# Order of DRAM requests in the setup of an attention and expert kernel: bias copies and far rows behind the stores of blocks 0 and 1, zeros in rows of 1 KB

## The diff under test

The request for `bias_d` and the four for `far_d` become a function that SyncE calls after the stores of block 1 instead of ahead of the load of block 4 and the stores of block 0. The two requests that write zeros take rows of 256 elements (1 KB) instead of 128.

```diff
-            sp.wait_ge(bias_line_ready, 1)
-            sp.dma_start(bias_d[:, :, :], bias_line[:, :].unsqueeze(1).to_broadcast([HEADS, COPIES, GW])).then_inc(bias_stored, 16)
-
-            for c0, c1 in ((0, FAR_STEPS * FAR_BLK - FAR_BLK), (FAR_STEPS * FAR_BLK, FAR_LINE)):
-                gap = far_d[:, :, c0:c1].rearrange("h r (n c) -> (h r) n c", c=P)
-                sp.dma_start(gap, zeros[0:2 * HEADS, 0:P].unsqueeze(1).to_broadcast(list(gap.shape))).then_inc(far_stored, 16)
-            sp.wait_ge(far_ready, 2)
-            for part, src in enumerate((far_hi[:, :].bitcast(FP32), far_lo[:, :])):
-                far_cols = far_d[:, part, (FAR_STEPS - 1) * FAR_BLK:FAR_STEPS * FAR_BLK].rearrange("h (n c) -> h n c", c=P)
-                sp.dma_start(far_cols, src.unsqueeze(1).to_broadcast([HEADS, FAR_BLK // P, P])).then_inc(far_stored, 16)
+            def bias_and_far():
+                sp.wait_ge(bias_line_ready, 1)
+                sp.dma_start(bias_d[:, :, :], bias_line[:, :].unsqueeze(1).to_broadcast([HEADS, COPIES, GW])).then_inc(bias_stored, 16)
+
+                for c0, c1 in ((0, FAR_STEPS * FAR_BLK - FAR_BLK), (FAR_STEPS * FAR_BLK, FAR_LINE)):
+                    gap = far_d[:, :, c0:c1].rearrange("h r (n c) -> (h r) n c", c=EMBD)
+                    sp.dma_start(gap, zeros[0:2 * HEADS, 0:EMBD].unsqueeze(1).to_broadcast(list(gap.shape))).then_inc(far_stored, 16)
+                sp.wait_ge(far_ready, 2)
+                for part, src in enumerate((far_hi[:, :].bitcast(FP32), far_lo[:, :])):
+                    far_cols = far_d[:, part, (FAR_STEPS - 1) * FAR_BLK:FAR_STEPS * FAR_BLK].rearrange("h (n c) -> h n c", c=P)
+                    sp.dma_start(far_cols, src.unsqueeze(1).to_broadcast([HEADS, FAR_BLK // P, P])).then_inc(far_stored, 16)
+
             for t in range(QB + 1):
                 if t + X_BUFS < NBLK:
                     load_x(t + X_BUFS)
                 store_qkv(t, t % 2)
+                if t == 1:
+                    bias_and_far()
```

## The computation

```python
q, k, v = shape(x @ Wq + bq), shape(x @ Wk + bk), shape(x @ Wv + bv)   # x: (2, 2048, 256), 16 heads of 16
scores = einsum('bhqd,bhkd->bhqk', q * scale, k)
scores = scores + rel_bias[bucket(mem - ctx)].transpose(2, 0, 1)[None] * 8.0   # 32 buckets, far distances share one
x = layernorm(x + softmax(scores) @ v @ Wo + bo)
...
x = layernorm(x + geglu(x, w1s, w2s, w3s) + sum_e where(argmax(x @ Wg) == e, geglu(x, W1[e], W2[e], W3[e]), 0))
```

## The kernel as it stood

| | before |
|---|---|
| time, median of 3 | 1798.86 us (1796.16 to 1803.28) |
| profiled execution's own time | 1795.07 us |
| its span | 1793.2 us |
| PE busy | 1725.0 us, 96% |
| ACT busy | 1161.9 us, 65% |
| DVE busy | 656.5 us, 37% |
| POOL busy | 534.7 us, 30% |
| share of the chain of waits on PE | 92% |
| share of the chain on SPq, DMA | 1%, 1% |
| DMA queue q1 | 142992 packets, 142.48 MB |

### Profiler output for the unedited kernel

One profiled execution on the slowest core, in us unless ns is written; L12 is line 12 of the kernel. 1 busy time (PEld: TensorE's weight loads), 2 busy tenths in 40 slices (PEclk: granted clock), 3 DMA queues, 4 the chain that ended last, 5 costly groups with the idle time before them and its releaser, 6 DMA issues.

```text
span 1793.2 us, 33913 instructions
## 1 busy us (share of the span) xinstructions
PE 1725.0 (96%) x10895; PEld 961.7 (54%) x10896; DVE 656.5 (37%) x1508; ACT 1161.9 (65%) x1436; POOL 534.7 (30%) x597
## 2 busy tenths in 40 slices
PE   7969999999999999999999999999999999999995
PEld 6822222222222222222222248888888888888885
DVE  6832222222222222222222244444445344444442
ACT  3359999999999999999999952222222222222221
POOL 5335353343434352525200011000004223232332
PEclk9989999999999999999999999999999999999998
DMA  7998957656565758575623213000202386626310
GB/s 195 337 204 169 257 171 144 175 139 187 128 192 123 195 124 197 123 198 121 173 51 53 47 55 123 13 12 13 59 13 69 87 318 222 220 77 215 141 37 27
DMA packets 176772, 242.19 MB, mean 135 GB/s; under 512 B 84140, under 2 KB 113326, under 8 KB 172720
## 3 DMA queue, kind: packets, MB, share of 16 engines
q1 hardware_dynamic: 142992, 142.48, 30.7%
q0 software_dynamic: 26224, 93.72, 18.0%
q10 hardware_dynamic: 7504, 5.29, 1.2%
HBM read 150.50 MB, written 91.98 MB: 135 GB/s over the span
## 4 chain that ended last, share of the span: by engine, by line
PE 92%; ACT 2%; DVE 2%; issue 1%; SPq 1%; DMA 1%; ACTq 0%; POOL 0%; POOLq 0%; DVEq 0%
PE psum L1513 27%; PE psum L1497 23%; PE psum L1588 22%; PE psum L1599 10%; PE psum L1608 3%; ACT probs L943 2%; PE psum L1547 2%; PE psum L1422 2%; PE psum L1542 1%; PE psum L1552 1%; PE psum L1435 1%; PE psum L1576 0%; SPq L520 0%; DMA k_d<-k_lo 0%; SPq L516 0%
## 5 line engine op out<-in xcount | busy, mean ns | idle before, releaser
L943 ACT ACTIVATE probs<-psum 128x1024 f32<-128x1024 f32 x1024 | 941.9, 1132 | 29.2 <-DVE psum L1165 26.2
L1513 PE MATMUL psum<-probs,v_stack 128*32 128x512 f32 x4096 | 546.4, 605 | 0.0
L1497 PEld LDWEIGHTS psum<-q_stack,k_stack 64*128 64x128 f32 x2048 | 188.8, 184 | 550.7 <-ACT probs L943 543.0
L1497 PE MATMUL psum<-q_stack,k_stack 64*128 64x512 f32 x2048 | 457.5, 493 | 17.5 <-ACT probs L943 14.8
L1165 DVE TENSOR_TENSOR psum<-psum,band 128x256 f32<-128x256 f32 (+3 forms) x608 | 217.5, 359 | 682.5 <-PE psum L1497 669.9
L1588 PE MATMUL psum<-w_parts,xt_hi 128*128 (+1 forms) x1088 | 347.1, 400 | 7.1 <-DVE xt_lo L1231 2.4
L973 ACT ACTIVATE hidden<-psum 128x512 f32<-128x512 f32 x136 | 81.4, 599 | 325.6 <-PE psum L1588 325.6
L1588 PEld LDWEIGHTS psum<-w_parts,xt_hi 128*128 128x128 f32 x1088 | 202.0, 189 | 56.8 <-issue 15.9
L789 POOL TENSOR_TENSOR pre_hi<-pre_raw,one_col 128x512 fp32r<-128x512 f32 x96 | 99.8, 1040 | 400.5 <-DMA pre_raw<-in_L_ffn_W 394.9
L1588 PE MATMUL psum<-w_parts,xt_lo 128*128 (+1 forms) x544 | 214.3, 394 | 0.0
L1599 PE MATMUL psum<-w_parts,ht_hi 128*128 (+1 forms) x1088 | 201.4, 285 | 2.3 <-DVE s_rows L1248 2.3
(11 more groups left out here) (193 smaller groups left out, 1109.4 us busy)
## 6 DMA issues: line engine op xcount, KB each, us to landing
w_parts<-parts_d SPq DMA_DIRECT2D x16, 3072.0 KB, 16.7
pre_raw<-in_L_ffn_W POOLq DMA_DIRECT2D x24, 1024.0 KB, 17.6
parts_d<-pre_hi POOLq DMA_DIRECT2D x24, 1024.0 KB, 6.0
parts_d<-pre_lo POOLq DMA_DIRECT2D x24, 1024.0 KB, 9.9
k_stack<-k_d SPq DMA_DIRECT2D x64, 256.0 KB
q_stack<-q_d SPq DMA_DIRECT2D x64, 128.0 KB
k_stack<-k_d SPq DMA_DIRECT2D x64, 128.0 KB
k_stack<-far_d SPq DMA_DIRECT2D x64, 112.0 KB
```

What stands on the lines that cost most here:

```text
L943: nc.scalar.activation(probs[:, at:at + 2, :], score_buf[BUF[n]], ACT.Exp).then_inc(exp_done, 1)
L1497: last = mm(buf[:, slot, :], k_stack[par][group, kc * P:(kc + 1) * P], q_stack[par][group, at:at + BLK], start=True, stop=True)
L1513: last = mm(p_acc[b][VCOLS * qb:VCOLS * (qb + 1), :], v_stack[b][:, kc, :], probs[:, c % RING * QB + 2 * half + slot, :], start=kc == 0, s ...
```

## Timing with the edit

The kernel needs nearly the same time, 0.27% more.

| | before | after |
|---|---|---|
| median of 20 runs each, side by side | 1797.8 us (1793.88 to 1803.28) | 1803.2 us (1799.76 to 1807.94) |
| profiled execution's own time | 1795.07 us | 1803.0 us |
| its span | 1793.2 us | 1801.2 us |
| PE busy | 1725.0 us | 1727.4 us |
| packets on queue q1 | 142992 | 142576 |

The ratio after / before is 1.0027, 95% interval 1.0018 to 1.0035: 5.4 us slower, small but clear of noise. Lines after the new function stand four lines lower in the kernel (L1059 is now L1063, L1165 is L1169).

A forecast was written before the change was run, and what follows sets the result against it. TensorE was taken to pace the projection blocks, with DMA reaching that pace in one place. 1798.86 - 1.6 (block 2's wait) + 0.3 (block 4) = 1797.6 us; predicted 1797.5 us, range 1793 to 1802.

The forecast's parts named there:

- the 1.3 us gain of the sum: Whole kernel: 1.6 us off for block 2's wait and 0.3 us added at block 4, from 1798.86 to 1797.6 us.
- the account of the projection blocks: Projection blocks: TensorE sets the pace; DMA reaches it in one place, VectorE's wait for block 0's stores before block 2.
- The wait of 2.60 us ahead of block 2 goes, 1.6 us less on the path: Before block 2's cast: VectorE's 2.60 us idle for block 0's stores vanishes once these go first, 1.6 us less.
- Block 2's stores land at 63.3 us, 2.5 us late: Before block 4: bias copies requested at about 39 plus 24.35 us give 63.3; the cast would start at 60.8.
- Rows of 1 KB take 1 to 2 us off: Zero requests ahead of block 2's stores: half the zero descriptors, estimated to take 1 to 2 us off.
- So TensorE loses 0 to 0.5 us: At block 4: 2.5 us late, less 1 to 2 us for longer rows and 1 us slack, leaves 0 to 0.5 us.
- the slack of 1 us: VectorE in an undisturbed block waits 0.95 to 1.15 us for ScalarE, so about 1 us of a stall is covered.
- The bands and the far rows are read after block 7, and nothing later moves: After the projection blocks: bands and far rows are read only after block 7, so no later work shifts.
- The strongest way to the other side: Stores queue behind both bias copies and block 1's traffic, land at 66 to 67; blocks 4, 5 stall 4 us, about 1801 us.

## Looking back

### Why the prediction was wrong

I forecast no change that matters, 1797.5 us with a range of 1793 to 1802. Measured were 1803.2 us against 1797.8, 0.27% slower (0.18% to 0.35%): outside the range and the other way from the 1.3 us gain of the sum. The 0.27% lies within the 0.5% that I had given 0.94, but the sign and the account of the projection blocks were wrong.

**The main cause.** The bias copies (1152 KB) read 16 partitions and hold the DMA for about 11.5 us at about 102 GB/s. Requested first, at 18 us, they fall for the most part in a stretch in which no store is ready yet (DMA share 0.92 from 20 to 30 us; in the changed kernel the first store is requested at 25.39). Requested behind block 1's stores, at 39.59 us, they leave that stretch at 0.39 and push everything behind them on the one queue back: block 2's stores land at 65.75 us, VectorE waits 5.75 us for them, and the stack loads of the attention are requested at 89.49 us instead of 83.28. TensorE stands still for 4.88 us behind that wait, and its clock falls. With the bias copies put back in front and only the far rows left late, the kernel took 1795.72 us against 1796.78 (ratio 0.9990, 0.9982 to 0.9999), so the loss turned into a small gain. With only the bias copies late it took 1800.56 against 1796.78 (ratio 1.0017, 1.0003 to 1.0031), and VectorE waited 3.58 us at block 4.

**Point by point.**

- "The wait of 2.60 us ahead of block 2 goes, 1.6 us less on the path": right. VectorE no longer waits there, and TensorE is busy for all of 43 to 55 us (10.44 of 12 us before).
- "Block 2's stores land at 63.3 us, 2.5 us late": right in kind, too small. They landed at 65.75. The bias request went out at 39.59 instead of 39 (0.6 us); from it to the landing were 26.16 us instead of 24.35 (1.8 us), as the queue was still moving block 1's stores at 370 GB/s from 38 to 42 us and the bias copies landed 15.9 us after their request, whereas in the kernel before it was quiet when they came and they took 13.7; and VectorE was ready at 60.02 instead of 60.8 (0.8 us). Together with the 2.5 us that is the wait of 5.75.
- "Rows of 1 KB take 1 to 2 us off": wrong. With the long rows alone, in the old order, the same stretch took 24.47 us instead of 24.35, and the time was the same (ratio 1.0, 0.9989 to 1.0011). I had priced packets with no row behind the 1 to 2 us, but in that stretch the DMA moved 102 GB/s, the rate of the bias copies, with either row length.
- "So TensorE loses 0 to 0.5 us": this is the step that failed, through the two points above. It lost 4.88 us in one gap, VectorE's 5.75 us less 0.87 of slack; the slack of 1 us was about right.
- Missing from the sum: the clock. Behind that gap TensorE ran at about half speed (granted 0.55 from 66 to 70 us, so nearly all at 1.2 GHz), and 24 q and k matmuls took 7.95 us instead of 5.67. With 18 extra matmuls ahead of the gap, which cut it to 1.56 us, the clock stayed at full speed under the same DMA traffic (370 to 400 GB/s), and the kernel took 1800.49 us against 1797.89 (its interval overlaps that of the changed kernel, so the size rests on the trace). The Trainium skill ("TensorE: Matmul & The Clock Gate", section "What's actually happening") has the clock fall to 1.2 GHz after idleness; the trace agrees for this gap. The length of a gap alone did not decide it in these runs: with only the rows of zeros lengthened, the clock fell behind a gap of 2.57 us (granted 0.58 from 24 to 26 us and 0.56 from 26 to 28 us), and with only the bias copies late it stayed at full speed behind one of 2.71 us.
- "The bands and the far rows are read after block 7, and nothing later moves": wrong for the queue, and misread for the far rows, which the stack loads fetch after block 5's stores (requested at 87.01 us before). Their readers do not wait, but the stores of block 2 and the requests behind them moved by 3.8 to 8.0 us, those of the stack loads by 6.2. With the bias copies in two halves the wait ahead of block 4 was only 1.69 us, yet the kernel took 1802.03 against 1797.89: waits of 2.21 and 3.00 us came at blocks 6 and 7, and 2.8 of the 5.2 us by which its attention ended late were lost behind the first scores.
- The strongest way to the other side, stores landing at 66 to 67 us and a stall of 4 us for about 1801 us, was near to what happened (65.75 us, and a gap of 4.88), but for a stall at block 5, which did not come, and for the clock. I gave it no chance of its own: its 1801 us lay inside my range.

**The balance.** At the first scores the changed kernel is 5.10 us late. The gap is 4.88; the half clock is 7.95 - 5.67 = 2.28 for the q and k matmuls and 0.62 - 0.35 = 0.27 for the norm matmuls ahead of them; off go 1.56 for the old gap and 0.88 because the first blocks ran earlier (VectorE's xt_lo, the low part of x, of block 2 at 32.17 against 33.05 us). That makes 4.99; 0.1 us is not assigned. 5.6 us at the end of the attention and 5.4 us in the medians are the same loss.

**Left open.** One late start is explained: with only the rows of zeros lengthened, the clock fell behind the first gap, and the first scores came 1.25 us later than before. Why the first blocks of the other executions lie up to 1.1 us apart, and what decides whether a gap costs the clock, was not tried. With only the bias copies late, the one trace shows 0.8 of the 3.8 us by which the medians differ.

### What to carry to other kernels

A slow transfer on an ordered queue belongs where the queue would otherwise be idle, even if nobody needs it for a long time; compare the DMA share of the stretch that it leaves with that of the stretch that it enters, before asking who reads the data. Price such a transfer by its bytes over the rate that the trace shows for its few partitions, not by its packets, and charge its delay to every later request, not just to the next wait. A gap of some microseconds in a busy TensorE is to be charged with the slow matmuls behind it as well: here 4.88 us of gap brought 2.55 us more (2.28 and 0.27). Shorter gaps did so in one trace (1.3 us more behind 2.57 us) and not in others (2.71 and 1.56 us).

### What the runs showed of the hardware

The rate of the bias copies did not depend on where they stood: 102 GB/s at 20 to 30 us before, and 110 to 112 GB/s from 43 to 55 us in the changed kernel and in the one with the bias copies alone late (stretches that hold a little of other traffic), at a DMA share of 0.92 to 0.94, while the stores from 128 partitions ran at 370 to 400 GB/s. So a DMA share near 1 does not mean that bytes flow. The Trainium skill ("SBUF — State Buffer", section "Door 1: The DMA port swizzle (why `[64,N]` ≈ `[32,N]`)") gives 104 GB/s for 1 MiB on 16 partitions; the trace agrees.

SyncE's issue time followed what was queued ahead of it: the request for far_hi, 16 KB, took 4.96 us behind the bias copies, 1.29 us behind block 1's stores, and 0.45 us ahead of all of them.

Half as many packets for the 416 KB of zeros did not shorten the stretch that they share with the bias copies: from the bias request to the landing of the fourth store it was 24.47 us against 24.35.
